# A four-stage transformer block on one core: constants filled by chunk, one load moved into the stage before, one VectorE step and several loads reordered

## What was changed

In the expert block, SP issues the load of the second chunk ahead of the small constants and of the third weight (`up`, loaded here only in the first of the two expert blocks), and VectorE takes the second chunk's moments ahead of the first gate; the low part of `up` is written behind that gate. In the projection, the early entries wait for the loads of their own chunk of queries and of the chunks of keys up to it; before, the first of them waited for all eight loads. In the attention, the ones of the keys' extra row are set chunk by chunk, behind the small `ones` tile; TensorE waits for each chunk's part at that chunk's first scores, ScalarE and VectorE no longer wait for any constants, and the identity of the layer norm is used, not one loaded again. SP loads the first chunk of context for the next block once it has gone through the seventh quad of eight. The context projection uses that, and loads its weight first. Code for a sharing of sums that was switched off (its lists were empty) is taken out, with its 1 MB tile.

```diff
@@ -899,12 +899,14 @@
         @block.sync
         def _(sp):
             if not prepared:
-                for n in range(3):
+                for n in range(2):
                     experts.weights.load(sp, n)
+            norm.load(sp, x_in, 1)
             for dst, src in experts.constants:
                 sp.dma_start(dst, src).then_inc(experts.constants_loaded, 16)
-            for i in range(1, 3):
-                norm.load(sp, x_in, i)
+            if not prepared:
+                experts.weights.load(sp, 2)
+            norm.load(sp, x_in, 2)
 
             def step(i, last):
@@ -1126,11 +1128,13 @@
             for k in range(KT):
                 low(k, X_BANKS[k], xT, k)
             if not prepared:
-                for n in range(3):
+                for n in range(2):
                     experts.weights.write_low(dve, n)
+            norm.take_moments(dve, 1, (experts.constants_loaded, experts.constants_due))
             start_gate(0)
             finish_gate(0)
-            norm.take_moments(dve, 1, (experts.constants_loaded, experts.constants_due))
+            if not prepared:
+                experts.weights.write_low(dve, 2)
             gate_hidden(0, KT)
 
             def step(i, last):
...
@@ -1201,6 +1207,10 @@
         self.keys_high_loaded = [sem(f"keys_high_loaded{c}") for c in range(QC)]
         self.entry_filled, self.entry_taken = sem("entry_filled"), sem("entry_taken")
         self.upto_loaded, self.peaks_set = sem("upto_loaded"), sem("peaks_set")
+
+    def chunk_of(self, n):
+        kind, a, _ = self.entries[n]
+        return a // TT if kind == "whole" else a
 
     def diagonals_by(self, i):
@@ -1453,10 +1463,10 @@
                     n = early_entry(i, place)
                     if n is None:
                         return
-                    if n == 0:
-                        for c in range(QC):
-                            pe.wait_ge(maxima.queries_high_loaded[c], 16)
-                            pe.wait_ge(maxima.keys_high_loaded[c], 16)
+                    c = maxima.chunk_of(maxima.early[i, place])
+                    pe.wait_ge(maxima.queries_high_loaded[c], 16)
+                    for each in range(c + 1):
+                        pe.wait_ge(maxima.keys_high_loaded[each], 16)
                     wait_for(pe, maxima.entry_taken, n)
                     if place >= 4:
                         pe.wait_ge(bank_drained, start + V0 + TT)
...
@@ -1754,14 +1746,14 @@
         bank_filled, bank_drained = sem("bank_filled"), sem("bank_drained")
         later_weight_ready, later_part_ready = sem("later_weight_ready"), sem("later_part_ready")
         diagonal_masked = sem("diagonal_masked")
-        share_added, products_done, sums_done = sem("share_added"), sem("products_done"), sem("sums_done")
+        products_done, sums_done = sem("products_done"), sem("sums_done")
         copied = sem("copied")
         numerators_ready, sums_inverted, chunk_out = sem("numerators_ready"), sem("sums_inverted"), sem("chunk_out")
         stored = [sem(f"stored{e}") for e in range(2)]
         block = ctx.enter_context(nc.Block())
 
         PARTS = 3
-        CONSTANTS = 3
+        CONSTANTS = 2
         def for_quads(engine, at):
 
             for u in range(UNITS):
@@ -1886,7 +1878,6 @@
                 wait_for(sp, later_loaded, 16 * (QC * g + c))
                 sp.dma_start(later_values[c % 2][:], by_token(later, g, TT * c, TT)).then_inc(later_loaded, 16)
 
-            sp.dma_start(identity[:], w["identity"]).then_inc(constants_loaded, 16)
             load_queries(0, 0)
             load_keys(0, 0)
             for dst, name in ((since, "since"), (counts, "later_counts")):
@@ -1975,6 +1966,11 @@
                     if g == 0:
                         load_beside_first(u)
                     at(g, u)
+                if g == QUADS - 2:
+
+                    for e in range(2):
+                        sp.wait_ge(stored[e], 16 * (QUADS // BATCH) * QC // 2)
+                    first_context.load(sp, context)
             for u in range(TAIL + 1):
                 at(QUADS - 1, UNITS + u)
             for e in range(2):
@@ -1982,9 +1978,11 @@
 
         @block.gpsimd
         def _(pool):
-            pool.memset(keys[PEAK_ROW : PEAK_ROW + 1, :, :, :].bitcast(fp32), 1.0).then_inc(constants_set, 1)
-            pool.wait_ge(constants_set, 1)
             pool.memset(ones[:], 1.0).then_inc(constants_set, 1)
+            for c in range(QC):
+                pool.wait_ge(constants_set, c + 1)
+                pool.memset(keys[PEAK_ROW : PEAK_ROW + 1, c, :, :].bitcast(fp32), 1.0).then_inc(constants_set, 1)
+            pool.wait_ge(constants_set, QC + 1)
             pool.wait_ge(constants_loaded, 16 * CONSTANTS)
 
             def weigh_later(g, c):
...
@@ -2067,8 +2047,6 @@
 
         @block.tensor
         def _(pe):
-            pe.wait_ge(constants_set, 2)
-
             def entry(e, g, ahead, n):
 
                 kind, a, k = entries[n]
@@ -2103,6 +2081,9 @@
             def scores(g, u, phase, heads):
                 c, j = units[u]
                 if heads[0] == 0:
+                    if phase == FIRST and j == 0:
+
+                        pe.wait_ge(constants_set, c + 2)
                     if j == 0:
                         pe.wait_ge(chunk_loaded[c], 2 * 16 * PARTS * (g + 1))
                         pe.wait_ge(peak_row_loaded[c], 16 * (g + 1))
...
@@ -2182,8 +2155,6 @@
 
         @block.scalar
         def _(act):
-            act.wait_ge(constants_set, 2)
-
             def filled(g, phase, use):
 
                 act.wait_ge(bank_filled, number(g, phase, use) + 1)
...
@@ -2267,9 +2235,6 @@
 
         @block.vector
         def _(dve):
-            dve.wait_ge(constants_set, 2)
-            dve.wait_ge(constants_loaded, 16 * CONSTANTS)
-
             def take_entry(g, n):
                 maxima.take(dve, n, banks[:, 0:QUAD, :], scratch, ENTRIES * g + n + 1)
@@ -2299,7 +2264,18 @@
             for_quads(dve, at)
 
 
-def project_context(nc, norm, experts, context, x_in, x_out, w):
+class FirstContext:
+
+
+    def __init__(self, nc, ctx):
+        self.mixed = ctx.enter_context(nc.sbuf_tensor("mixed_f", [P, TT, D], fp32))
+        self.loaded = ctx.enter_context(nc.semaphore("loaded_f"))
+
+    def load(self, sp, context):
+        sp.dma_start(self.mixed[:], context[0:CHUNK, :].rearrange("(t p) d -> p t d", p=P)).then_inc(self.loaded, 16)
+
+
+def project_context(nc, norm, experts, first_context, context, x_in, x_out, w):
 
     with ExitStack() as ctx:
         def sbuf(name, shape, dt=fp32):
@@ -2309,16 +2285,15 @@
             return ctx.enter_context(nc.semaphore(f"{name}_o"))
 
         wo = Split(sbuf, "Wo", [P, KT, D])
-        identity = sbuf("identity", [P, P])
+        identity = norm.identity
         weights = Weights(sem, [(wo, w["Wo"].rearrange("(k p) n -> p k n", p=P), sbuf("Wo_staged", [P, KT, D])[:])], "o")
 
-        mixed = [sbuf(f"mixed{e}", [P, TT, D]) for e in range(2)]
+        mixed = [first_context.mixed, sbuf("mixed1", [P, TT, D])]
         result = [sbuf(f"result{e}", [P, TT, D]) for e in range(2)]
         mixedT = [Split(sbuf, f"mixedT{e}", [P, KT, CHUNK]) for e in range(2)]
         banks = ctx.enter_context(nc.psum_tensor("banks_o", [P, BANKS, CHUNK], fp32))
-        identity_loaded = sem("identity_loaded")
         bank_filled, high_ready, bank_drained = sem("bank_filled"), sem("high_ready"), sem("bank_drained")
-        context_loaded = [sem(f"context_loaded{e}") for e in range(2)]
+        context_loaded = [first_context.loaded, sem("context_loaded1")]
         residual_loaded = [sem(f"residual_loaded{e}") for e in range(2)]
         stored = [sem(f"stored{e}") for e in range(2)]
@@ -2349,8 +2324,6 @@
                     result[i % 2][:], x_in[i * CHUNK : (i + 1) * CHUNK, :].rearrange("(t p) d -> p t d", p=P)
                 ).then_inc(residual_loaded[i % 2], 16)
 
-            sp.dma_start(identity[:], w["identity"]).then_inc(identity_loaded, 16)
-            load_context(0)
             weights.load(sp, 0)
             load_context(1)
             load_residual(0)
@@ -2382,7 +2355,6 @@
                 for k in range(KT):
                     turn(pe, banks[:, X_BANK + k, :], mixed[e], tile(k), identity).then_inc(bank_filled, 1)
 
-            pe.wait_ge(identity_loaded, 16)
             pe.wait_ge(context_loaded[0], 16)
             turn_context(0)
             weights.wait(pe, 0)
...
```

More of the change, by code:

```diff
@@ L1169, with __init__ @@
 class Maxima:
-    def __init__(self, nc, ctx):
+    def __init__(self, nc, ctx, identity):
+        self.identity = identity
         def sbuf(name, shape, dt=fp32):
@@ L1617, in _, with causal_product_attention @@
             all_steps(dve, step, peeled=QC)
-def causal_product_attention(nc, qT, kT, v, later, context, w, maxima):
+def causal_product_attention(nc, qT, kT, v, later, context, w, maxima, first_context):
     with ExitStack() as ctx:
@@ L1648, in causal_product_attention @@
         TAIL = LAG + 5
```

(29 more changed lines are left out.)

## What the kernel has to compute

```python
x = x + attn_a(layernorm(x))     # convolution, 16 blocks of causal attention
x = x + ffn(layernorm(x))        # 8 experts of rank 64, the best one by softmax
x = x + attn_b(layernorm(x))     # 16 heads; masked scores are 0, not -inf
x = x + ffn(layernorm(x))        # the same weights again
# ffn:
    probs = softmax(x_flat @ Wr.T + br)
    h = einsum('nd,erd->ner', x_flat, A); y = einsum('ner,eor->neo', h, B) / 64
    out = y[best expert] * probs[best expert]
# attn_b:
    scores = einsum('bthd,bshd->bhts', q, k) * tril
    out = softmax(scores / sqrt(T)) @ v @ Wo
```

## Where the time went without the edit

| what | value |
|---|---|
| time, median of 3 runs | 2688.58 us (2688.18 to 2688.76) |
| the profiled execution's own time | 2688.34 us |
| its span in the trace | 2686.7 us |
| mean granted TensorE clock | 0.967 |
| PE busy | 2508.6 us (93%) |
| DVE / ACT / POOL busy | 1453.1 / 1144.9 / 753.2 us |
| DMA | 266.91 MB, mean 99 GB/s |

### One profiled run, no edit

One profiled execution on the slowest core, in us unless ns is written; L12 is line 12 of the kernel. 1 busy time (PEld: TensorE's weight loads), 2 busy tenths in 40 slices (PEclk: granted clock), 3 DMA queues, 4 the chain that ended last, 5 costly groups with the idle time before them and its releaser, 6 DMA issues. The chain is left out here.

```text
span 2686.7 us, 42342 instructions
## 1 busy us (share of the span) xinstructions
PE 2508.6 (93%) x15328; PEld 1484.1 (55%) x15328; DVE 1453.1 (54%) x1758; ACT 1144.9 (43%) x2653; POOL 753.2 (28%) x579
## 2 busy tenths in 40 slices
PE   6999999699989999699999999999999999798999
PEld 4777777488778777333333333333333332576877
DVE  4565565467643365366665656665666650235674
ACT  3444454221233433255655546554656556211121
POOL 1333433223234543321313132221213131104221
PEclk9999999799999999799999989998999999898999
DMA  4111111132435543562424232423224220462322
GB/s 124 48 47 47 47 67 59 63 126 94 142 135 201 208 162 143 165 154 64 109 61 97 66 84 64 107 68 88 68 64 91 53 48 9 162 250 84 125 104 78
DMA packets 180731, 266.91 MB, mean 99 GB/s; under 512 B 11360, under 2 KB 67040, under 8 KB 180576
## 3 DMA queue, kind: packets, MB, share of 16 engines
q1 hardware_dynamic: 178672, 257.47, 32.3%
q0 software_dynamic: 1904, 7.34, 0.8%
HBM read 172.24 MB, written 92.27 MB: 98 GB/s over the span
## 5 line engine op out<-in xcount | busy, mean ns | idle before, releaser
L2239 ACT ACTIVATE exps_b<-banks_b 128x512 f32<-128x512 f32 (+3 forms) x1280 | 616.3, 532 | 449.9 <-PE banks_b L2112 445.6
L1254 DVE TENSOR_REDUCE piece_peaks_m<-banks_b 128x4 f32<-128x2048 f32 x179 | 410.5, 2293 | 328.7 <-PE banks_b L1242 328.7
L2112 PE MATMUL banks_b<-queries_b,keys_b 97*128 97x512 f32 (+3 forms) x1280 | 457.4, 429 | 23.8 <-ACT turned_out_b L2213 8.4
L2112 PEld LDWEIGHTS banks_b<-queries_b,keys_b 97*128 97x128 f32 x1280 | 202.3, 191 | 471.6 <-ACT exps_b L2239 417.7
L2010 POOL TENSOR_TENSOR exps_b<-exps_b,since_b 128x512 f32<-128x512 f32 x128 | 163.5, 1278 | 599.2 <-ACT exps_b L2239 599.2
L2131 PE MATMUL banks_b<-exps_b,values_b 128*32 128x512 f32 (+3 forms) x2560 | 304.6, 548 | 0.4 <-POOL exps_b L2010 0.2
L2142 PE MATMUL banks_b<-exps_b,ones_b 128*32 128x512 f32 (+3 forms) x2560 | 304.6, 548 | 0.0
L434 POOL TENSOR_TENSOR probs_a<-probs_a,over_sums_a 128x512 f32<-128x512 f32 x64 | 65.9, 1040 | 278.1 <-DVE over_sums_a L762 278.1
L1038 ACT ACTIVATE xT_high_e<-banks_e 128x512 fp32r<-128x512 f32 x64 | 34.3, 602 | 247.8 <-PE banks_e L234 247.8
L171 POOL TENSOR_TENSOR var_eps_n<-moments_n,eps_n 128x4 f32<-128x4 f32 x31 | 6.5, 209 | 475.9 <-DVE moments_n L144 458.5
L661 ACT ACTIVATE probs_a<-masked_a,minus_peak_a 128x128 f32<-128x128 f32 x256 | 99.0, 393 | 42.3 <-DVE minus_peak_a L757 42.3
(11 more groups left out here) (257 smaller groups left out, 4707.8 us busy)
## 6 DMA issues: line engine op xcount, KB each, us to landing
x_n<-x SPq DMA_DIRECT2D x25, 1024.0 KB, 6.1
queries_b<-qT SPq DMA_DIRECT2D x96, 256.0 KB, 5.5
keys_b<-kT SPq DMA_DIRECT2D x96, 256.0 KB, 5.2
result_e<-x SPq DMA_DIRECT2D x16, 1024.0 KB, 5.5
result_a<-x SPq DMA_DIRECT2D x8, 1024.0 KB, 5.4
x<-result_a SPq DMA_DIRECT2D x8, 1024.0 KB, 4.3
x<-result_e SPq DMA_DIRECT2D x8, 1024.0 KB, 7.5
qT<-queries_high_p SPq DMA_DIRECT2D x8, 1024.0 KB, 4.3
```

The lines of the kernel that those rows point to most:

```text
L1254: dve.tensor_reduce(peaks[:, :, a, 3 + k], four, AX.X, ALU.max).then_inc(self.entry_taken, 1)
L2112: pe.matmul(out[:, 0 : CHUNK - q0], keys[0 : ROWS + 1, j // TT, h, tile(j % TT)], queries[0 : ROWS + 1, c, h, q0:], start=True, stop=True, ...
L2239: act.activation(exps[u % KEPT][:, h, 0:width], bank[:, 0:width], ACT.Exp, scale=B_SCALE).then_inc(bank_drained, 1)
```

## Forecast, written ahead of the run

TensorE, busy 93% of the span, was taken to bound the kernel nearly everywhere, so idle time saved should reach the end in full. Terms 5 + 3 + 4 + 5 + 4 = 21 us gave 2668 us, 8 times in 10 between 2661 and 2677.

## Timing with the edit

Run time went down by 0.9%.

The changed kernel took 2663.17 us (median of 4 runs, 2661.57 to 2667.94) against 2688.67 us of the kernel before on the same chip (4 runs, 2688.18 to 2690.52): 0.991 of its time, 95% interval 0.9896 to 0.9924. The two profiled executions have spans of 2662.5 and 2686.7 us, 24.2 us apart.

The account below looks back on a forecast made before the run.

Parts of the forecast that it names:

- Experts, moments ahead of the gate: Expert blocks: GpSimd starts some 5 us sooner, TensorE's 5.19 us wait goes; 5 us won in the second, 3 in the first.
- Projection, one wait of 4.4 us shrinking to a quarter: Projection: TensorE's one wait of 4.4 us for the entries' loads shrinks to that for a quarter of them; 4 us.
- Attention, forecast 5 us: Attention's start: peaks ready early; end of query and key loads, then the row's DMA, sets the start, about 5 us sooner.
- Context projection, forecast 4 us: Context projection's start, after TensorE's 11.86 us: the chunk is already there, the weight, now first load, becomes the limit; 4 us.
- The other side: Late `up` outweighs moved moments, peaks' row queues behind constants, context's 1 MB delays last rows, clock lost: 2692 us; slower 0.02.

## Afterwards

### Why the prediction was right

Forecast were 2668 us, between 2661 and 2677; measured 2663.17 us, 0.991 of the time before. The view behind it, that TensorE bounds the kernel and that what it stands idle less at five places comes back in full, held: TensorE's work is the same, the five stretches are 22.4 us shorter, and the whole execution 24.2 us. The terms held less well than their sum: one was 2.4 us too low and another 2.0 us too high, so that part of the closeness is luck.

**The main cause of the measured outcome** is the sum of five waits of TensorE that the change ended or shortened; 22.4 of the 24.2 us between the two profiled executions lie in these five stretches: 8.7 us in the two expert blocks (2.5 and 6.2), 6.4 us at the first early entry of the projection, 4.3 us at the start of the context projection, 3.0 us at that of the attention. Each part was taken back alone, with the rest of the change in place, and three of the five stretches went back to their old length: with VectorE's moments of the second chunk behind the gate again, the second expert block took 35.58 us up to its second logits (29.54 with the change, 35.76 before), and the kernel 2672.97 us; with all eight loads of queries and keys awaited before the first entry, the entry took 13.01 us (6.40 and 12.75); without the early load of context, that start took 17.00 us (12.83 and 17.09), and the kernel 2670.66 us. The first expert block went beyond its old length with the moments put back, to 41.85 us (36.12 and 38.63). At the attention's start, putting back VectorE's wait for the constants took back 1.85 of the 3.0 us. A further 1.6 us lie in the body of the attention. The runs don't show them to be the change's: the same code took 1167.4 to 1174.3 us there (1174.75 before).

Point by point:

- Experts, moments ahead of the gate, forecast 5 us in the second block and 3 us in the first; measured 6.2 and 2.5. The mechanism was right. In the second block the 5.17 us wait was followed by a turn at half clock, 3.2 us in place of 1.75, which the forecast left out. In the first, the forecast held that the late third weight would delay the logits; it did, by 1.89 us, and the half clock behind that wait (14 matmuls 0.43 us apart in place of 0.23) took 2.8 us more in this execution. Against that stand the old wait of 5.19 us and 1.9 us of half clock behind it. That 5 less 2 came near to 2.5 is luck: the forecast left out a half clock on either side. With the old load order and the early moments the block took 36.72 us: the late weight's cost went, and a wait for the same weight's low part came.
- Projection, one wait of 4.4 us shrinking to a quarter, forecast 4 us; measured 6.4. **This is the term that was mis-sized most in the gain's favour**: the wait itself was 4.36 us and went wholly, but TensorE came out of it at half clock (a mean of 0.76 over the next 8 us, 1.00 after the change), 2.0 us more. With the wait put back, both came back: 4.29 us, and 2.3 us.
- Attention, forecast 5 us; measured 3.0. The step was that the peaks are ready early, and that the end of the query and key loads, with the row's DMA behind them, sets the start. **The kind was right and the size was not**: the row was issued 8.1 us earlier in its stage, but the last load of keys landed 12.3 us into the stage before and after, and the row, behind the counts, at 13.0; it took 7.1 us from its issue to the first scores in place of 2.0. The fill of the ones by chunk gave nothing: with TensorE waiting for all of them the first scores started 12.28 us into the stage, against 13.15.
- Context projection, forecast 4 us with the weight as the new limit; measured 4.3, with ScalarE waiting for the weight and TensorE for its low part.
- The other side, a time of 2692 us through a late third weight, a row behind the constants, 1 MB beside the last quad and a lost clock: the first two were real (4.7 us in the first expert block, 5 us more from the row's issue to its use) but smaller than what stood against them; of the third no cost was seen, and the clock gained (0.973, before 0.967).

The sum of 21 us is 3.2 us short of the 24.2 between the spans. Every wait was priced at its own length, and the half clock behind it left out: the entry gave 2.4 us more than forecast and the second expert block 1.2. The context gave 0.3 more, the first expert block 0.5 less, and the attention's start 2.0 less; 1.6 us of the attention's body and 0.2 elsewhere came on top. On the clock the Trainium skill, "TensorE: Matmul & The Clock Gate", section "HAM oscillation — how this bites in real kernels", says that a wait for a DMA can throw TensorE back to the low clock and that the next work then starts slow. The traces here agree (0.43 us from one 512-column matmul to the next behind a wait of 4.3 us, 0.23 us elsewhere).

### What to carry to other kernels

Where one engine is busy 93% of the time, look for what is left at the seams between stages, and at each seam for the wait that ends last. Moving one small step (here 2.8 us of moments) ahead of a chain that doesn't need it was worth 6 us in a block, more than the early load (4.3 us). Price a wait of TensorE with the matmuls that run at half clock behind it, and take the sum of such stretches, not the whole time, as the measure: here single executions of one kernel lay up to 12 us apart, while four of the short stretches repeated within 0.7 us; the first expert block did so only within 3.1. And a small transfer that is issued earlier doesn't land earlier by as much: behind 1.5 MB of loads it took 7 us, alone 2. Look also at what the issuing engine sends next, since that comes forward with it.

### What the runs showed of the hardware

- A VectorE step with two inputs in SBUF stood while GpSimd was in a long operation. In the changed kernel the gate's last step (128x32, 0.19 us before, when GpSimd was idle) started at 526.94, 0.41 us after GpSimd's 3.60 us multiplication, and ended at 530.17, 0.04 us after it. A reduction and a reciprocal beside the same operation took 0.18 us. The Trainium skill, "SBUF — State Buffer", section "Who interferes with whom", states that VectorE and GpSimd share a port pair that is an exclusive lock, that a VectorE instruction with two SBUF inputs contends with a GpSimd one that reads SBUF, and that the order of issue decides who blocks. The traces agree for the 3.60 us operations; beside GpSimd's step of 1.02 us on 128x4 in the same gate (525.43 to 526.45) two such VectorE steps took 0.19 us each. Early moments put GpSimd's norm onto the gate, at 3.2 us; here TensorE's tile products hid it.
- The same instructions met TensorE's slow stretches in different places from run to run. In the first block, which no kernel of this study changes, TensorE's first turn of the experts came between 505.79 and 508.86 us. The body of the attention took 1167.4 to 1174.8 us, in steps that go with the granted clock: between the same two stores near its end 55.6 us in six executions (clock 1.00) and 58.5 in two (0.94), and between two stores in its middle 60.2 us (0.97) to 65.3 (0.87). And in the first expert block two of five executions with early moments and late third weight ran the half clock ahead of the logits, not behind them, and were 2.3 to 2.7 us shorter (33.39 and 33.83 against 36.12).
- A row of 8 KB, issued 6.1 us into the attention, landed later than one issued 8.3 us into it (first scores 13.15 and 12.28 us into the stage). Both landed 0.2 us behind the load of the counts issued ahead of them, which itself landed 12.8 and 11.9 us into the stage; the 1 MB load behind the row went out at 7.0 and 9.0 us. Whether that load is what slowed those ahead of it stays open.
